# A new interleaving of the steps in one turn of a software-pipelined decoder layer

### What does this kernel compute?

```python
# attn: Nystrom attention, 64 landmarks; xattn: cross-attention on ctx (16 x 64 x 256), masked keys
attn1, attn2, attn3 = softmax(q @ k_l.T), softmax(q_l @ k_l.T), softmax(q_l @ k.T)
V = attn2
for _ in range(6):                      # pseudo-inverse of attn2, 64 x 64 for each head
    KV = attn2 @ V
    V = 0.25 * V @ (13 * I - KV @ (15 * I - KV @ (7 * I - KV)))
x = x + (attn1 @ (V @ (attn3 @ v))) @ Wout + bout
x = x + cross_attention(layernorm(x), ctx, mask)
# ffn: the last row of a batch selects one of 8 experts (256 -> 512 -> 256)
h = gelu(layernorm(x) @ W1[sel] + b1[sel])
x = x + 0.3 * ((h @ W2[sel] + b2[sel]) @ Wo + bo)
```

### What does the change do?

TURN is replaced by another order of the same steps. The list begins at another point of the loop (the steps from about D.mx3.1.2 on, which stood at the end of a turn, stand at its start with one more turn back), and steps also change places with their neighbours. No instruction, tile or dependence is changed; the semaphore counts, the banks and the places of the nine fusing steps follow from the list. The greatest number of turns back stays 3.

```diff
--- before.py
+++ after.py
@@ -27,33 +27,34 @@
 
 
 TURN = """
-    S.x A.p3T.6-1 P.xnTb.0-2 A.p3T.7-1 A.p3T.4-1 A.zT.0-1 P.s1.0-1 A.xnTb.1-2 A.xnTb.0-2 P.zT.1-1
-    A.zT.1-1 P.qx.0-2 P.z-1 P.qx.1-2 D.lnA D.mx1.0.2-1 G.b7.0.1-1 D.mx1.0.1-1 D.mx1.0.3-1 D.z-1
-    D.mx1.0.0-1 A.qx.0-2 P.iT.0-1 P.iZ.0-1 A.qx.1-2 A.az.0.0-1 D.wb.0.1-1 D.wb.0.0-1 P.sx.0-2 A.az.0.1-1
-    P.sx.1-2 D.mxx.0.0-2 D.mxx.0.3-2 P.y3.0-3 G.lnA D.mxx.0.1-2 D.mxx.1.3-2 D.mxx.0.2-2 P.xnTa.0
-    D.mxx.1.2-2 P.xnTa.1 P.jT.0-1 D.mxx.1.1-2 D.mxx.1.0-2 P.jZ.0-1 D.y3.0-3 P.mTx-2 A.xnTa.0 A.xnTa.1
-    D.ut.0.1-1 D.ut.0.0-1 D.uz.0.0-1 P.s1.1-1 D.uz.0.1-1 A.mTx-2 D.mx1.1.3-1 G.b7.1.1-1 P.iZ.1-1
-    A.az.1.1-1 D.mx1.1.2-1 G.b7.1.0-1 P.iT.1-1 P.k.0 D.wb.1.1-1 D.mx1.1.0-1 D.wb.1.0-1 D.mx1.1.1-1
-    A.az.1.0-1 A.k.0 P.tx.0-2 A.ex.0.0-2 A.ex.0.2-2 A.ex.0.1-2 A.ex.0.3-2 P.tx.1-2 P.jT.1-1 D.ut.1.1-1
-    D.ut.1.0-1 P.mT1-1 P.jZ.1-1 A.ex.1.1-2 A.ex.1.2-2 A.ex.1.0-2 D.uz.1.0-1 D.uz.1.1-1 P.denx.0-2 P.k.1
-    A.ex.1.3-2 A.mT1-1 P.denx.1-2 D.recx.0.0-2 D.recx.0.1-2 P.ox.0-2 A.k.1 D.recx.1.0-2 P.ox.1-2
-    D.ox.0-2 D.recx.1.1-2 D.ox.1-2 G.b7.2.0-1 G.b7.2.1-1 P.vx-1 P.iZ.2-1 A.az.2.1-1 P.iT.2-1 D.wb.2.1-1
-    D.wb.2.0-1 D.vx-1 P.v.0 P.wx.0-2 P.wx.1-2 G.kxbd-1 P.t1.0-1 D.v.0 D.wx.0-2 D.wx.1-2 D.lnC-2
-    A.az.2.0-1 A.e1.0.3-1 P.jT.2-1 A.e1.0.1-1 G.rsC-2 P.jZ.2-1 D.uz.2.0-1 D.ut.2.1-1 P.q.0 D.ut.2.0-1
-    D.lmk.0 P.v.1 G.b7.3.1-1 D.uz.2.1-1 A.e1.0.2-1 P.iZ.3-1 G.b7.3.0-1 P.iT.3-1 A.e1.0.0-1 A.nmC-2
-    A.az.3.0-1 D.lmk.1 P.xnTc.0-2 P.xnTc.1-2 A.az.3.1-1 A.xnTc.0-2 D.v.1 D.wb.3.0-1 A.xnTc.1-2 A.q.0
-    D.wb.3.1-1 P.jT.3-1 P.jZ.3-1 P.gate-2 D.ut.3.1-1 G.b7.4.1-1 D.ut.3.0-1 D.uz.3.1-1 D.uz.3.0-1 D.lmq.0
-    A.gate-2 G.b7.4.0-1 P.t1.1-1 P.logit-2 P.iT.4-1 D.logit-2 D.wb.4.1-1 A.e1.1.0-1 A.e1.1.3-1
-    A.e1.1.2-1 P.den1.0-1 D.wb.4.0-1 D.rec1.0.0-1 P.iZ.4-1 A.az.4.1-1 P.q.1 A.az.4.0-1 G.ksq A.e1.1.1-1
-    D.rec1.0.1-1 P.jT.4-1 S.out-3 S.ctx S.exp-2 A.q.1 P.jZ.4-1 P.den1.1-1 D.lmq.1 D.uz.4.1-1 D.ut.4.1-1
-    D.ut.4.0-1 D.uz.4.0-1 G.qbd D.rec1.1.0-1 G.b7.5.1-1 P.kx P.s2 D.kx G.b7.5.0-1 P.iZ.5-1 A.az.5.0-1
-    P.iT.5-1 D.wb.5.0-1 A.az.5.1-1 P.h.3-2 D.wb.5.1-1 P.h.1-2 A.h.3-2 P.jZ.5-1 D.s2 D.uz.5.0-1 P.s3.0
-    A.e2 D.uz.5.1-1 D.mx3.0.2 P.y-1 A.e3.0.2 D.mx3.0.1 D.y-1 A.e3.0.1 P.h.2-2 D.rec1.1.1-1 G.kbd
-    P.o1.0-1 P.o1.1-1 D.o1.0-1 D.o1.1-1 D.mx3.0.0 A.h.1-2 P.h.0-2 P.s3.1 A.h.2-2 P.p3T.2 A.h.0-2
-    P.w1.1-1 A.e3.0.0 G.base-2 D.mx3.0.3 D.soft2 D.w1.1-1 D.mx3.1.0 P.w1.0-1 A.e3.0.3 D.w1.0-1 D.lnB-1
-    P.p3T.0 A.p3T.2 D.mx3.1.2 G.row-2 G.xr G.lnB-1 A.p3T.0 P.x2T A.e3.1.0 P.p3T.3 A.p3T.3 A.x2T P.p3T.1
-    P.y3.1-2 A.e3.1.2 D.mx3.1.1 D.y3.1-2 A.e3.1.1 D.mx3.1.3 A.p3T.1 P.a.0 P.a.1 P.zT.0 P.p3T.5 A.a.0
-    P.p3T.6 A.a.1 A.e3.1.3 P.p3T.7 A.p3T.5 P.p3T.4 G.b7.0.0 G.x1b-1 P.xnTb.1-1
+    S.x D.mx3.1.2-1 P.x2T-1 A.p3T.1-1 A.e3.1.0-1 P.p3T.2-1 D.mx3.1.3-1 P.y3.1-3 A.p3T.3-1 A.x2T-1
+    P.a.1-1 A.p3T.2-1 D.mx3.1.1-1 P.a.0-1 A.p3T.0-1 A.e3.1.2-1 P.zT.0-1 D.y3.1-3 A.a.1-1 P.p3T.6-1
+    A.e3.1.3-1 P.p3T.7-1 A.a.0-1 D.lnA A.e3.1.1-1 P.s1.0-1 A.p3T.6-1 A.p3T.7-1 P.p3T.5-1 P.p3T.4-1
+    P.xnTb.1-2 G.b7.0.1-1 A.p3T.5-1 A.p3T.4-1 D.mx1.0.1-1 P.xnTb.0-2 P.zT.1-1 G.b7.0.0-1 A.zT.0-1
+    A.xnTb.1-2 A.xnTb.0-2 D.mx1.0.3-1 P.iT.0-1 P.qx.0-2 D.mx1.0.2-1 A.zT.1-1 G.lnA P.z-1 P.qx.1-2 D.z-1
+    D.wb.0.0-1 P.iZ.0-1 D.mx1.0.0-1 A.qx.0-2 D.wb.0.1-1 A.qx.1-2 A.az.0.0-1 P.sx.0-2 A.az.0.1-1 P.sx.1-2
+    D.mxx.0.1-2 D.mxx.0.0-2 D.mxx.1.3-2 D.mxx.1.2-2 D.mxx.0.2-2 D.mxx.1.0-2 P.xnTa.0 P.y3.0-3
+    D.mxx.1.1-2 D.mxx.0.3-2 D.y3.0-3 P.jZ.0-1 P.jT.0-1 D.uz.0.1-1 A.xnTa.0 P.xnTa.1 D.ut.0.1-1 A.xnTa.1
+    D.ut.0.0-1 P.s1.1-1 D.uz.0.0-1 P.mTx-2 D.mx1.1.1-1 D.mx1.1.3-1 A.mTx-2 P.iZ.1-1 A.az.1.0-1 S.out-3
+    A.az.1.1-1 D.mx1.1.0-1 G.b7.1.1-1 G.b7.1.0-1 P.iT.1-1 P.k.0 G.x1b-2 P.tx.0-2 D.wb.1.0-1 D.wb.1.1-1
+    A.k.0 D.mx1.1.2-1 A.ex.0.0-2 A.ex.0.1-2 A.ex.0.2-2 P.tx.1-2 A.ex.0.3-2 P.jT.1-1 A.ex.1.0-2 D.lmk.0
+    P.mT1-1 P.denx.0-2 D.ut.1.1-1 A.ex.1.3-2 A.ex.1.1-2 D.ut.1.0-1 P.jZ.1-1 A.ex.1.2-2 D.recx.0.0-2
+    D.uz.1.1-1 G.b7.2.0-1 D.recx.0.1-2 G.b7.2.1-1 P.v.0 P.denx.1-2 D.uz.1.0-1 A.mT1-1 P.ox.1-2
+    D.recx.1.0-2 D.recx.1.1-2 P.k.1 D.ox.1-2 P.ox.0-2 P.vx-1 P.iT.2-1 P.iZ.2-1 D.ox.0-2 D.v.0 A.k.1
+    D.vx-1 P.wx.0-2 D.wx.0-2 P.wx.1-2 A.az.2.0-1 D.lmk.1 A.az.2.1-1 D.wb.2.1-1 P.t1.0-1 D.wb.2.0-1 P.q.0
+    P.jT.2-1 D.wx.1-2 A.e1.0.3-1 P.jZ.2-1 G.ksq A.e1.0.2-1 D.lnC-2 G.rsC-2 A.e1.0.0-1 A.e1.0.1-1
+    D.ut.2.1-1 D.uz.2.1-1 P.v.1 D.ut.2.0-1 D.uz.2.0-1 P.iZ.3-1 G.b7.3.1-1 D.v.1 A.q.0 A.nmC-2 G.b7.3.0-1
+    P.iT.3-1 S.ctx A.az.3.0-1 D.wb.3.1-1 P.xnTc.0-2 P.xnTc.1-2 A.az.3.1-1 D.wb.3.0-1 P.jT.3-1 P.jZ.3-1
+    A.xnTc.0-2 A.xnTc.1-2 P.gate-2 D.lmq.0 D.ut.3.1-1 P.t1.1-1 D.ut.3.0-1 G.b7.4.1-1 A.gate-2 G.b7.4.0-1
+    D.uz.3.1-1 G.kxbd-1 D.uz.3.0-1 P.logit-2 P.iT.4-1 D.logit-2 P.den1.0-1 D.wb.4.0-1 S.exp-2 P.iZ.4-1
+    D.wb.4.1-1 D.rec1.0.0-1 A.e1.1.2-1 A.e1.1.0-1 A.az.4.0-1 P.q.1 A.az.4.1-1 P.jZ.4-1 A.e1.1.3-1
+    D.rec1.0.1-1 P.jT.4-1 A.q.1 A.e1.1.1-1 P.kx D.lmq.1 P.den1.1-1 G.qbd D.ut.4.1-1 P.s2 G.b7.5.1-1
+    D.ut.4.0-1 D.uz.4.1-1 G.b7.5.0-1 D.uz.4.0-1 P.iZ.5-1 P.iT.5-1 D.kx D.s2 D.wb.5.1-1 A.az.5.1-1
+    A.az.5.0-1 D.wb.5.0-1 D.rec1.1.0-1 P.h.1-2 P.jZ.5-1 D.uz.5.0-1 A.e2 G.base-2 A.h.1-2 P.h.3-2
+    D.uz.5.1-1 A.h.3-2 P.s3.0 D.mx3.0.0 D.mx3.0.3 P.y-1 P.h.0-2 A.e3.0.0 D.y-1 D.rec1.1.1-1 P.o1.0-1
+    P.o1.1-1 P.h.2-2 A.e3.0.3 D.o1.0-1 G.kbd D.o1.1-1 D.mx3.0.1 A.h.0-2 P.s3.1 D.mx3.0.2 A.h.2-2 G.row-2
+    P.w1.1-1 A.e3.0.1 D.mx3.1.0 D.soft2 P.w1.0-1 A.e3.0.2 D.w1.1-1 D.w1.0-1 D.lnB-1 G.xr P.p3T.1 P.p3T.0
+    P.p3T.3 G.lnB-1
 """
 
 
```

### What did one profiled run look like?

One profiled execution on the slowest core, in us unless ns is written; L12 is line 12 of the kernel. 1 busy time (PEld: TensorE's weight loads), 2 busy tenths in 40 slices (PEclk: granted clock), 3 DMA queues, 4 the chain that ended last, 5 costly groups with the idle time before them and its releaser, 6 DMA issues.

```text
span 1585.8 us, 51531 instructions
## 1 busy us (share of the span) xinstructions
PE 1493.7 (94%) x22852; PEld 986.8 (62%) x22852; DVE 990.4 (62%) x1994; ACT 748.6 (47%) x1434; POOL 570.4 (36%) x682
## 2 busy tenths in 40 slices
PE   3789999999999999999999999999999999998774
PEld 2565657676666667666666767566665767565543
DVE  1327675766677676767677576767767576666430
ACT  1424464455536454554636455563646445462321
POOL 4112435342523434352423534261433534241311
PEclk9999999999999999999999999999999999999977
DMA  6110010100101010100100010000101010000101
GB/s 211 62 62 11 8 32 29 34 19 15 44 17 35 27 34 28 34 15 17 45 17 32 29 34 28 30 19 17 45 17 32 29 34 20 13 32 15 32 14 43
DMA packets 40000, 52.01 MB, mean 33 GB/s; under 512 B 9426, under 2 KB 30178, under 8 KB 39778
## 3 DMA queue, kind: packets, MB, share of 16 engines
q1 hardware_dynamic: 39778, 48.71, 9.3%
HBM read 36.11 MB, written 12.59 MB: 31 GB/s over the span
## 4 chain that ended last, share of the span: by engine, by line
PE 88%; issue 5%; POOL 2%; DVE 1%; ACT 1%; POOLq 1%; DMA 1%; SPq 0%; DVEq 0%; ACTq 0%
PE bank L1014 39%; PE bank L1234 7%; PE bank L1032 7%; PE bank L1042 6%; PE bank L1221 4%; PE bank L1122 4%; PE bank L1223 3%; PE bank L1083 3%; PE bank L1190 2%; PE bank L1102 2%; PE bank L1022 2%; PE bank L1131 2%; PE bank L1203 2%; PE bank L1210 1%; PE bank L1116 1%
## 5 line engine op out<-in xcount | busy, mean ns | idle before, releaser
L521 POOL TENSOR_TENSOR b<-ut,eye 128x256 f32<-128x256 f32 x192 | 136.9, 731 | 362.6 <-DVE ut L868 343.2
L679 ACT ACTIVATE az<-bank 128x320 f32<-128x320 f32 x192 | 66.7, 399 | 171.8 <-PE bank L1032 171.8
L1014 PE MATMUL bank<-xnT_c,w1e 128*128 128x512 f32 x256 | 123.7, 617 | 8.2 <-DMA row_e<-w2o_row 8.1
L1014 PE MATMUL bank<-xnT_a,wqkv 128*128 128x512 f32 x256 | 128.5, 626 | 1.7 <-ACT xnT_a L595 1.7
L901 DVE TENSOR_REDUCE m<-bank 128x8 f32<-128x512 f32 x128 | 83.7, 685 | 67.1 <-PE bank L1190 66.6
L868 DVE SCALAR_TENSOR_TENSOR ut<-ut,bank 128x256 f32<-128x256 f32 x160 | 60.0, 416 | 101.6 <-PE bank L1042 101.6
L697 ACT ACTIVATE pT<-bank 128x512 f32<-128x512 f32 x128 | 67.9, 602 | 116.8 <-PE bank L1223 116.6
L1014 PE MATMUL bank<-w2e,hT 128*128 128x256 f32 x512 | 117.3, 382 | 0.8 <-ACT hT L734 0.8
L877 DVE SCALAR_TENSOR_TENSOR uz<-uz,bank 128x320 f32<-128x320 f32 x192 | 78.6, 437 | 57.5 <-PE bank L1042 57.5
L465 POOL TENSOR_TENSOR xr<-x_in,bout_row 128x1024 f32<-128x1024 f32 x16 | 37.9, 2366 | 212.5 <-DVE x L938 212.5
L911 DVE RECIPROCAL oT_x<-bank 128x256 f32<-128x256 f32 x64 | 107.6, 1724 | 8.4 <-PE bank L1234 6.6
(11 more groups left out here) (198 smaller groups left out, 3252.0 us busy)
## 6 DMA issues: line engine op xcount, KB each, us to landing
x_in<-in_x SPq DMA_DIRECT2D x16, 512.0 KB, 3.9
w1e<-in_W SPq DMA_DIRECT2D x16, 512.0 KB, 3.3
w2e<-w2o SPq DMA_DIRECT2D x16, 512.0 KB, 4.2
out<-base SPq DMA_DIRECT2D x16, 512.0 KB, 3.0
row_e<-w2o_row SPq DMA_DIRECT2D x16, 128.0 KB, 4.6
hT<-in_W2T SPq DMA_DIRECT2D x2, 512.0 KB, 5.4
ctxT<-in_ctxT SPq DMA_DIRECT2D x16, 64.0 KB, 1.9
w2o<-hT SPq DMA_DIRECT2D x2, 512.0 KB
```

The lines of the kernel that those rows point to most:

```text
L521: return g.tensor_tensor(b7[:, q, :], ut[:, q, :], eye[28 if it else 7][:].unsqueeze(1) .broadcast_to([P, 4, LM]), ALU.subtract).then_inc( ...
L1014: last = mm(dst, lhsT, rhs, start=(k == 0), stop=(k == len(pairs) - 1))
```

### How fast was the old version?

| | |
|---|---|
| median of 3 runs | 1586.03 us (1583.92 to 1587.55) |
| profiled execution, its own time | 1587.55 us |
| its span | 1585.8 us |
| TensorE matmul busy | 1493.7 us (94%) |
| VectorE busy | 990.4 us (62%) |
| ScalarE busy | 748.6 us (47%) |
| GpSimd busy | 570.4 us (36%) |
| mean DMA rate | 33 GB/s |

### What was expected?

TensorE was taken to bound the kernel. Gains of 2 us in the fill, 1 us of visible waits and about 1 us of hidden stalls, with 0 us in the drain, made -4 us: 1586 to 1582 us, range 1567 to 1594 us.

### What happened to the run time?

The edit cost 0.66% of the run time.

| | before | after |
|---|---|---|
| median | 1586.79 us (1583.92 to 1587.77) | 1597.20 us (1595.10 to 1597.82) |
| ratio | | 1.0066, 95% interval 1.0049 to 1.0084 |
| span of the profiled execution | 1585.8 us | 1592.4 us |
| TensorE busy in it | 1493.7 us | 1508.1 us |
| TensorE idle in it (span less busy) | 92.1 us | 84.3 us |

The kernel is slower by about 10 us. It executes the same 22852 matmul records. In the profiled execution, which was some 3 us faster than the median of the timed ones, TensorE is busy for 14.4 us more and idle for 7.8 us less. The granted clock of TensorE is not the same in every execution: its mean over the whole kernel was 0.980 in the profiled execution before and 0.986 in the one after, and 0.982 to 0.984 in the timed ones after.

A forecast was written before the change was run, and what follows sets the result against it.

The forecast's parts named there:

- only waits can be won or lost in the steady turns: Steady turns: TensorE is busy 99.95 us of 100, so a new order can't shorten them by removing visible waits.
- 1 us for hidden stalls: Steady turns: about 1 us won from short stalls hidden in busy matmuls.
- Visible waits: Steady turns: TensorE's visible waits sum to 1 or 2 us over the middle 1000 us; 1 us won.
- the move of the turn's start is only a renaming: Turn boundary: the same steps follow each other across it, so only swaps between neighbours are left; no size given.
- the fill would win about 2 us: Start: the 20.8 us wait stays; waits for exponentials (3.5 us) and block-diagonal queries (2.3 us) may shrink, 2 us won.
- the drain would change nothing: Last batch: order fixed by dependences, the 8.1 us wait for the expert's row and clock of 0.59 stay; 0 us.
- The way to slower that was named, the reciprocals: Before wx: VectorE's reciprocals could open 0.6 us waits in 16 turns, about 10 us; slower by any way had chance 0.23.

### Why was the prediction wrong?

The forecast was 1582 us, 4 us faster, with a range up to 1594 us. Measured were 1597.2 us, 10.4 us slower.

**The main cause.** Each time that the next step on TensorE uses another array shape (128*128, 64*64, 32*128, 128*32), TensorE loses some 0.16 us on average: the next weights are not loaded under the running matmul, and between two loads 0.76 us pass in place of 0.24 us. The old list has 52 such changes in a turn, the new one 60. The turn went from 89.98 to 91.21 us, 1.23 us for eight changes, or 0.154 us each. Moving four steps of TensorE in the old list, and nothing else, brought it to 60 changes as well: a turn of 91.26 us and 1604.2 us in all. Moving three steps of TensorE in the new list, to 57 changes, brought the turn to 90.73 us and the time to 1586.8 us (some 3 us of this gain are a higher granted clock).

Both ways that is 0.16 us for each change, but the figure is a net one. In the kernel before, step mT1 took 0.70 us to the start of the next step, which needs a bank that VectorE has yet to empty; in the changed kernel another step stands between, and it takes 0.59 us. Summed over all steps of a turn, each held against like steps with like neighbours, such hidden stalls fell by 0.14 us, so the eight changes by themselves cost about 1.36 us, 0.17 us each. And with three changes fewer a new stall of 0.12 us opened, without which they would have given 0.20 us each. The price depends on the shapes: 0.19 us for one more change where the expert's two full-array products are parted.

**That only waits can be won or lost in the steady turns: this was the step that failed.** The prediction read "busy 99.95 us of 100" as a fixed amount of work and left 1 us for hidden stalls; what the order of array shapes costs inside the busy time stood in its sum at nothing. Visible waits did fall by about 1 us in 1000 (busy 998.71 to 999.75 us), as forecast, and hidden stalls by some 2 us (0.14 us in each of 15 turns), near the 1 us forecast. But busy time contains what a change of shape costs: with the same 22852 matmuls it rose by 14.4 us in the profiled execution, from 1493.7 to 1508.1 us. Eight changes over the 15 to 16 turns are 18 to 20 us (that it wasn't all of this goes with the higher granted clock of that execution, 0.986 against 0.980), and the old list with eight more changes had 20.8 us more busy time at the same clock of 0.980, at an idle time that stayed (92.1 and 93.0 us). This term could have been read from the kernel before: there the expert's product h.2, alone between steps of other shapes, took 1.92 us from its start to the next one's, while h.3 and h.1 side by side took 3.63 us, 1.82 us each:

```profile
769.31 1.98 PE L1014 MATMUL bank<-xnT_c,w1e 128*128 128x512 f32 x4
771.23 1.92 PE L1234 MATMUL bank<-pT,y_bd 128*32 128x512 f32 x16
```

In the changed kernel h.3 and h.1, now parted, took 3.82 us. The order in the diff then says how often each case occurs.

**That the move of the turn's start is only a renaming.** In the steady part nothing spoke against it: in the middle turns of the kernels before and after and of the two with four and with three TensorE steps moved, a step's time followed from its own kind and from whether its neighbours share its shape, to 0.04 us and but for the two stalls named above, rotated list or not. It was not tried by itself, and the nine fusing steps also shift in the fill.

**That the fill would win about 2 us.** Borne out: it won 2.9 us. Step jT.3 of the second batch has the same 2336 matmul records ahead of it in both kernels, and starts at 209.3 us before and at 206.4 us after. TensorE's idle time up to there fell by 5.3 us, of which the 3.2 us wait for the second batch's normalised rows is one part, and its busy time rose by 2.4 us.

**That the drain would change nothing.** Its big waits stayed: 8.1 us for the expert's row in both. From jT.3 of the fifteenth batch to the end, the same 2057 matmul records took 204.4 us before and 199.6 us after, but at a granted clock of 0.88 and 0.92. That clock differs between executions of one kernel: the kernel before took 1579.5 us in one with a mean of 0.986 and 1588.9 us in one with 0.979. So these 4.8 us can't be put down to the order. The sum for the two profiled executions is 2.9 us won in the fill, 14.3 us lost in the thirteen turns between, and 4.8 us less at the end: 6.6 us lost.

**The way to slower that was named, the reciprocals, had nearly the right time (1596 us) and the wrong cause.** It wanted TensorE to wait about 0.6 us in each turn behind VectorE's four reciprocals. In 1000 us of steady turns the changed kernel shows no wait of TensorE at all, and VectorE's idle time ahead of the reciprocals rose from 8.4 to 19.1 us. Taking the two other VectorE steps out from among the reciprocals did not give time back: the turn rose from 91.21 to 91.50 us, as the reciprocals then began later and a TensorE step had to wait for the bank that VectorE empties behind them. That its total came so near was chance. A rival with a fitting total is not borne out by the total; only the row of the wait can do that.

**What stays open.** Which part of the 5.3 us of idle time that closed in the fill comes from the order of the first batches' steps and which from the places of the fusing steps wasn't tried. Nor was the price of a change of shape measured outside a full turn, with matmuls of another type or size.

### What carries over to other kernels?

When TensorE is busy all the time, count what is inside its busy time: go through its steps in order and count how often the array shape changes. Here each change cost some 0.16 us, about a tenth of a 1.8 us projection, so that steps of one shape belong side by side as long as no wait opens. Check each such move for its data: a regrouping by shape alone opened waits and took 2.1% more time than the kernel before, and a similar careless splitting 5%, part of it a granted clock that fell behind the wait. And look at the time from one start to the next: a stall of 0.1 us stands in no row of waits.

### What did the runs show of the hardware?

- A change of array shape costs on both sides. The last full-array matmul of a run is followed after 0.52 us in place of 0.43 us, and the first one of the next run has its second matmul after 0.53 us in place of 0.43 us (starts of 128x512 float32 matmuls at full granted clock). The idle time of the weight loader grows from 0.24 to 0.76 us at the change. The smaller arrays cost another amount: 64*64 steps took about 0.11 us more when the next step had another shape and 0.05 us more when the one ahead had (iT: 0.515, 0.575 and 0.625 us with a like step behind, with one ahead, and with none); for the 128*32 step denx it was 0.11 and 0.02 us.
- The profile puts that 0.76 us down to another engine ("DVE wb") where TensorE, it seems, was waiting for nobody: the same 0.76 us stands at the change in both kernels, once as "issue" and once as a wait for VectorE.
- After a wait of 2.35 us in each turn TensorE's granted clock fell to 0.50 for some 3.4 us (the old list, broken up with no care for the data). In the new list, regrouped by shape alone, the longest single wait of a steady turn was 1.0 us and it stayed at 1.00.
- The steady turn repeats to a few ns when no wait is open (91.206 to 91.207 us in most turns of the changed kernel; single turns took up to 0.46 us more), so that 0.16 us, which is 0.01% of the whole time, can be read in one trace, though the timed runs of a kernel scatter by several us.
